# Cross-attention: the query bias by column-strip matmuls, and the last normalised rows stored ahead of the last keys and values

**Trace summary.** How to read it: one execution, slowest core, us unless ns; L and a number is a source line. 1 busy time by engine, 2 the same in 40 slices (tenths; PEclk the granted TensorE clock), 3 DMA queues, 4 the chain that set the end, 5 groups by cost and what they waited for, 6 DMA issues and landing times.

```text
span 2152.5 us, 56243 instructions
## 1 busy us (share of the span) xinstructions
PE 2123.1 (99%) x25034; PEld 610.7 (28%) x25034; DVE 1925.8 (89%) x1193; ACT 1801.6 (84%) x1923; POOL 17.3 (1%) x28
## 2 busy tenths in 40 slices
PE   7999999999999999999999999999999999999998
PEld 3544322222222222222222222222222222222222
DVE  2335599999999999999999999999999999999998
ACT  1212599999999999999999999999999999999995
POOL 0001000000000000000000000000000000000000
PEclk9999999999999999999999999999999999999999
DMA  8346624223422324223422333233422332232321
GB/s 288 118 149 225 177 73 104 77 77 89 124 67 82 93 74 103 83 72 104 109 82 71 101 95 92 62 84 91 120 77 75 94 96 81 68 85 79 97 55 51
DMA packets 202212, 212.33 MB, mean 99 GB/s; under 512 B 18791, under 2 KB 136175, under 8 KB 201965
## 3 DMA queue, kind: packets, MB, share of 16 engines
q1 hardware_dynamic: 199420, 208.16, 34.6%
q10 hardware_dynamic: 2544, 0.53, 0.1%
HBM read 170.38 MB, written 38.26 MB: 97 GB/s over the span
## 4 chain that ended last, share of the span: by engine, by line
PE 97%; DVE 1%; DMA 1%; issue 0%; SPq 0%; ACT 0%; POOL 0%; ACTq 0%; DVEq 0%
PE bank L1119 40%; PE bank L1131 37%; PE bank L1189 5%; PE bank L1151 5%; PE bank L1035 4%; PE bank L1046 4%; PE bank L1162 1%; PE bank L1015 1%; PE bank L1247 1%; DVE stats L1473 0%; PE bank L1174 0%; DVE arena L1491 0%; DMA x_normal<-arena 0%; DMA arena<-in_ctx_dram 0%; PE bank L988 0%
## 5 line engine op out<-in xcount | busy, mean ns | idle before, releaser
L1377 ACT ACTIVATE arena<-bank,shift 128x1024 f32<-128x1024 f32 x1600 | 1691.7, 1112 | 140.7 <-PE bank L1119 133.8
L1694 DVE TENSOR_TENSOR arena<-arena 128x2048 f32<-128x2048 f32 x736 | 1641.4, 2283 | 67.4 <-ACT arena L1377 65.6
L1119 PE MATMUL bank<-qs,ks 32*64 32x512 f32 x12800 | 920.8, 613 | 4.6 <-ACT arena L1377 4.0
L1131 PE MATMUL bank<-arena,vg 128*32 128x512 f32 x6400 | 853.3, 605 | 1.2 <-ACT arena L1377 1.2
L1131 PEld LDWEIGHTS bank<-arena,vg 128*32 128x32 f32 x6400 | 126.0, 108 | 652.1 <-ACT arena L1377 650.5
L1119 PEld LDWEIGHTS bank<-qs,ks 32*64 32x64 f32 x12800 | 205.7, 130 | 371.0 <-ACT arena L1377 228.1
L1189 PE MATMUL bank<-wp,arena 128*32 128x168 f32 (+2 forms) x2464 | 153.6, 321 | 0.0
L1151 PE MATMUL bank<-xt,wq 128*32 128x256 f32 (+2 forms) x2016 | 143.0, 355 | 0.0
L1189 PEld LDWEIGHTS bank<-wp,arena 128*32 128x32 f32 x2464 | 80.1, 110 | 184.3 <-issue 165.3
L1334 ACT ACTIVATE arena<-bank,bk_c 128x512 f32<-128x512 f32 (+1 forms) x28 | 18.0, 642 | 130.4 <-PE bank L1035 124.1
L1151 PEld LDWEIGHTS bank<-xt,wq 128*32 128x32 f32 x2016 | 65.5, 110 | 150.8 <-issue 132.9
(11 more groups left out here) (89 smaller groups left out, 394.8 us busy)
## 6 DMA issues: line engine op xcount, KB each, us to landing
ks<-k_full SPq DMA_DIRECT2D x160, 320.0 KB, 3.1
vg<-v_full SPq DMA_DIRECT2D x160, 320.0 KB, 3.8
p_b<-p_tails SPq DMA_DIRECT2D x128, 128.0 KB, 4.2
arena<-in_x_dram SPq DMA_DIRECT2D x15, 1024.0 KB, 9.8
q_full<-qs SPq DMA_DIRECT2D x32, 256.0 KB, 2.0
out_dram<-arena SPq DMA_DIRECT2D x32, 256.0 KB, 2.2
x_normal<-arena SPq DMA_DIRECT2D x7, 1024.0 KB, 7.6
xin<-x_normal SPq DMA_DIRECT2D x28, 256.0 KB, 10.3
```

The source lines that it names most:

```text
L1119: mm = nc.tensor.matmul(bank[out, 2 * (i % RING) + h % 2, :], ks[rows_of(h), keys], qs[rows_of(h), g, :], start=True, stop=True)
L1131: mm = nc.tensor.matmul(bank[rows_of(h), o_bank(u), :], vg[:, t, rows_of(h)], pt[t % PR][:, h, :], start=(t == 0), stop=False, skip_group_ ...
L1377: nc.scalar.activation(pt[t % PR][:, 2 * pair:2 * pair + 2, :], bank[:, first:first + 2, :], ACT.Exp, scale=SCALE, bias=shift[:, g:g + 1]) ...
L1694: nc.vector.tensor_tensor(a[:, :, :], (pt[t - 1] if k <= 2 else a)[:, :, :], pt[t % PR][:, :, :], ALU.add).then_inc(p_added, 1)
```

**Timings so far.**

| what | value |
| --- | --- |
| time, median of 3 runs | 2154.9 us (2151.96 to 2155.5) |
| the profiled execution | 2154.18 us, span 2152.5 us |
| busy share of PE, DVE, ACT | 99%, 89%, 84% |
| chain that ended last, PE's share | 97% |
| mean granted clock, whole span | 0.996 |
| granted clock, 60 to 80 us | 0.91 |
| two modulation-column matmuls (4 passes) in the chain, at 57.80 us | 0.34 us |
| in the chain at 243.87 us: scores, then weighted values, 8 passes each | 1.98 us, 1.86 us |
| the same later, 16 passes of scores, 8 of values, at 252.94 us | 1.12 us, 1.00 us |
| DMA share in 225:230, 230:235, 235:240 | 0.89, 1.02, 1.07 |
| issue of the last keys' store, of the last values' | 232.58 us, 233.00 us |
| first two tiles' exponentials done | 238.14 us |

**Reference program.**

```python
def _ada_ln(x, c, W_ss, b_ss):
    mu = jnp.mean(x, axis=-1, keepdims=True)
    var = jnp.mean((x - mu) ** 2, axis=-1, keepdims=True)
    h = (x - mu) / jnp.sqrt(var + EPS)
    ss = jax.nn.silu(c) @ W_ss + b_ss
    scale, bias = jnp.split(ss, 2, axis=-1)
    return (1.0 + scale)[:, None, :] * h + bias[:, None, :]
...
xq = _ada_ln(x_q, t_vec, Wss_q, bss_q)
xkv = _ada_ln(x_kv, t_vec, Wss_kv, bss_kv)
q = (xq @ Wq + bq).reshape(B, Lq, nh, dh)
kv = (xkv @ Wkv + bkv).reshape(B, Lkv, 2, nh, dh)
k = kv[:, :, 0]
v = kv[:, :, 1]
scores = jnp.einsum('bqhd,bkhd->bhqk', q, k) / jnp.sqrt(jnp.float32(dh))
attn = jax.nn.softmax(scores, axis=-1)
out = jnp.einsum('bhqk,bkhd->bqhd', attn, v).reshape(B, Lq, H)
return x_q + (out @ Wp + bp)
```

**Change tried.** The query bias was sixteen matmuls with a 128x128 block of `wq` as weights and one column of `mod` moving. Now the bias column of `mod` is copied 32 wide into `silu_w`, which serves as 128x32 weights, and `wq` moves in 128 columns; the four groups of 128 outputs go to the four strips of 32 PSUM rows. VectorE copies the 128x128 result to SBUF, and one matmul against columns of the identity turns it into the 128x4 form. That adds one job to the values' queue of PSUM banks. The store of block 7 of x moves ahead of the stores of the last keys and values.

```diff
-                    store_stage(7)
+                            store_stage(7)
                     stored(KB - 1)
...
-                    def query_bias():
+                    def query_bias_rows():
                         pe.wait_ge(wq_in, 16 * HG)
+                        pe.wait_ge(mod_wide, 1)
                         pe.wait_ge(v_taken, BIAS_JOB - 1)
-                        for m in range(NG):
-                            for k in range(FT):
-                                mm = nc.tensor.matmul(bank[:, 5 + 2 * (BIAS_JOB % 2), m:m + 1], wq[:, k, m * P:(m + 1) * P],
-                                                      mod[:, 0, FT + k:FT + k + 1], start=(k == 0), stop=(k == FT - 1))
+                        for k in range(FT):
+                            for c in range(HG):
+                                mm = nc.tensor.matmul(bank[rows_of(c), 5 + 2 * (BIAS_JOB % 2), 0:P], silu_w[:, k, :],
+                                                      wq[:, k, c * P:(c + 1) * P], start=(k == 0), stop=(k == FT - 1))
                         mm.then_inc(v_done, 1)
+
+                    def query_bias_columns():
+                        pe.wait_ge(v_taken, BIAS_JOB + 1)
+                        nc.tensor.matmul(bank[:, 5 + 2 * ((BIAS_JOB + 1) % 2), 0:NG], ss_row[:, 1, 0:P], ident[:, 0:P:DH],
+                                         start=True, stop=True).then_inc(v_done, 1)
...
+                            if s == 1 and i == 2:
+                                query_bias_columns()
                             if kind == "c" and (c < KB - 1 or i == 0):
                                 values(s, i)
...
                             if s == 1 and i == 1:
-                                query_bias()
+                                query_bias_rows()
...
                     def query_bias():
                         dve.wait_ge(v_done, BIAS_JOB + 1)
-                        nc.vector.tensor_tensor(bq_c[:, :], bank[:, 5 + 2 * (BIAS_JOB % 2), 0:NG], bq_in[:, :], ALU.add
+                        nc.vector.tensor_copy(ss_row[:, 1, 0:P], bank[:, 5 + 2 * (BIAS_JOB % 2), 0:P]).then_inc(v_taken, 1)
+                        dve.wait_ge(v_done, BIAS_JOB + 2)
+                        nc.vector.tensor_tensor(bq_c[:, :], bank[:, 5 + 2 * ((BIAS_JOB + 1) % 2), 0:NG], bq_in[:, :], ALU.add
                                                 ).then_inc(v_taken, 1)
...
                     modulation(0, v_before(1) - 1)
+                    dve.wait_ge(v_taken, v_before(1))
+                    nc.vector.tensor_copy(silu_w[:, :, :], mod[:, 0, FT:2 * FT].unsqueeze(2).broadcast_to([P, FT, DH])
+                                          ).then_inc(mod_wide, 1)
                     prepare(2)
```

More of the change, by code:

```diff
@@ L219, in attention @@
             wq_scaled = sem("wq_scaled")
+            mod_wide = sem("mod_wide")
             xs_in = [sem(f"xs_in{i}") for i in range(4)]
@@ L255, in v_before @@
                 kind, c = SEQ[s]
-                done = 2 + (2 if s >= 1 else 0) + (1 if s >= 2 else 0)
+                done = 2 + (2 if s >= 1 else 0) + (2 if s >= 2 else 0)
                 for k, n in SEQ[:s]:
@@ L262, in attention @@
             KQ_JOBS = FT * N_SEQ
-            V_JOBS = 2 + 2 + 1 + TPB * (KB - 1) + 2
+            V_JOBS = 2 + 2 + 2 + TPB * (KB - 1) + 2
             BIAS_JOB = v_before(1) + 2
             def v_job(s, j):
-                return v_before(s) + j + (1 if s == 1 and j >= 2 else 0)
+                return v_before(s) + j + (2 if s == 1 and j >= 2 else 0)
             OUT_CUTS = (0, 176, 344, QB)
@@ L1544, in take_values @@
                             n = v_job(s, j)
-                            if n == BIAS_JOB + 1:
+                            if n == BIAS_JOB + 2:
                                 query_bias()
```

**Estimate beforehand.** TensorE was taken to bound the kernel; 1.6 + 1.4 + 3.5 + 2.5 = 9.0 us saved, less half a microsecond for what slack eats, gave 2146.5 us, range 2142.5 to 2151.5.

**After the run.** New time over old: 0.9968, so close to no change.

The changed kernel takes 2146.8 us (median of 12 executions, 2144.6 to 2150.0) against 2154.9 us (2152.0 to 2156.6, 12) for the kernel before on the same chip: a ratio of 0.9968, 95% interval 0.9960 to 0.9975. That is 6.9 us by the ratio, 5.4 to 8.6 by its interval; the medians differ by 8.1 us. The profiled execution has a span of 2146.2 us (2152.5 before). The mean granted clock of the span is 0.998 (0.996).

A forecast was written before the change was run, and what follows sets the result against it.

The forecast's parts named there:

- terms for the bias: First part, query bias: about 1.6 us saved directly and another 1.4 us in the transposes behind it.
- terms for the store: Start of attention, last store of normalised rows: 3.5 us from landing earlier and 2.5 us from the clock dip.
- TensorE carries the chain in the first part: Projections of keys, values and first queries: TensorE carries nearly all waits; what it loses there is lost to the end.
- The bias itself: Query bias: passes from 3.47 to an estimated 1.5 us, plus 0.35 us for the column matmul; about 1.6 us saved.
- The clock behind the bias: Sixteen transposes behind the query bias: back from 3.13 to 1.75 us if TensorE no longer looks idle; 1.4 us saved.
- The store lands at about 239 us: Start of attention: store issued nearly 6 us earlier, landing one microsecond after ScalarE is free; 3.5 us saved.
- the clock dip: After ScalarE's 4.56 us wait at the start of attention: granted clock 0.52 costs some 2.5 us, mostly to go too.
- The rival, VectorE's additions out of step with TensorE: Attention: ScalarE waits for free buffers, each of 32 units loses 0.2 us, about 2160 us; chance of slower 0.05.

**Why the prediction was right, and where a step missed.**

The prediction said 2146.5 us, 2142.5 to 2151.5; measured were 2146.8 us. The direction and the main cause hold. Its terms for the bias were too small and its terms for the store too large, so that the time came out this near is partly luck: the forecast was 8.4 us of gain, and measured were 6.9 us by the ratio and, when both kernels were run again, 5.6.

**The main cause of the gain is the query bias, which TensorE now makes in a third of the time, and behind which its clock stays whole.** In the profiled executions the stretch from the start of the bias to the next values job became 3.92 us shorter: the bias matmuls went from 3.47 to 1.01 us, the transposes behind them from 3.13 to 1.90 us. With the bias alone changed the kernel gained 3.2 us, ratio 0.9985 (0.9976 to 0.9994); with the store alone moved it was 0.9998 (0.9989 to 1.0007).

Point by point:

- *TensorE carries the chain in the first part, so what it saves there reaches the end.* Right. The lead of 4.88 us behind the bias was still 4.80 us at the first exponentials, 155 us later, and with the bias alone ScalarE's wait at the third tile did not grow (4.35 us, 4.56 before).
- *The bias itself: 1.5 us for the strip passes and 0.35 us for the column matmul, 1.6 us saved.* Right in kind, too small: 1.01 and 0.12 us in the chain, 2.3 us saved. (The row behind the 0.35 us was of four passes; this matmul has two.) The estimate was drawn from the modulation rows with 256 columns (1.86 us) and allowed too little for half the columns; the column matmul's first weight load starts at 73.34 us, under the projection before it, which ends in the chain at 73.93. The old form took as long with 128 moving columns as with one (3.57 and 3.47 us), so the saving lies in the narrow weights or in the four strips; no run tells these two apart.
- *The clock behind the bias: once the passes of one moving column are gone, the transposes return from 3.13 to 1.75 us, 1.4 us saved.* Right, they took 1.90 us. When three rounds of the old bias were made, TensorE ran at half clock from 72 us to the end of them and the 96 passes took 16.65 us; with 128 columns moved behind the same weights they took 10.72 us at full clock (one execution each). In the original kernel the effect comes and goes: behind the old bias the half clock stood in two traces of three, worth 1.23 us in the transposes and 0.34 us behind them in the profiled pair. So the whole of it, 1.57 us, is there when the half clock is, and its mean is less.
- *The store lands at about 239 us, one microsecond after ScalarE is free: 3.5 us saved.* This step failed. Set against the first exponentials, the third tile's came 1.25 us earlier, not 3.5: the wait went from 4.56 to 3.31 us. Against the first exponentials the store was issued 5.8 us earlier, nearly the 6 that were said, but from issue to landing it took 10.61 us and not 6.08. The step itself counted 0.5 MB of keys and values that leave its way; at the 370 GB/s or so that the engines moved, these are worth 1.4 us, nearly what was measured, and put the landing at 241.2 us. The 239 us are over 2 us earlier than that and follow from no number that it gives. What was still ahead of the store held it up: when the next load of keys and values, 0.66 MB, was put behind it as well, the wait fell to 0.83 us and the kernel took 2141.9 us (one execution). Its span of 2140.2 us is 3.7 us shorter than that of the second trace of the changed kernel, which also had a whole clock up to this wait.
- *With the shorter wait the clock dip, 2.5 us, mostly goes.* This failed too. The dip's cost was sized well enough, although the forecast set eight passes of scores (1.98 us) against a row of sixteen (1.12 us): with the old store and 128 moving columns in the old bias those eight took 1.09 us at full clock. But it did not mostly go, and that it shrank because of the store is not shown. In the profiled pair the dip shrank by 1.15 us of time, from 3.4 to 1.7 us of withheld clock (one less the granted clock, times the length), and in a second trace of the changed kernel it was 1.7 us again. But with the store alone moved it was 3.4 us behind a wait of 3.22 us, and with 128 moving columns in the old bias and the old store it was 1.7 us behind one of 4.39 us. Only where the wait was 0.83 us did the clock stay whole.
- *The rival, VectorE's additions out of step with TensorE, 0.2 us a unit.* Did not happen: from the tail scores of unit 0 to the end the changed kernel lost 0.9 us in all, where 32 units at 0.2 us would be 6.4, and 0.66 of the 0.9 us lie in one gap of TensorE.

So the store's half of the forecast (6.0 us) was 3.6 us too high: 2.4 us were found in the profiled pair, and nothing clear of zero with the store alone. The bias's half (3.0 us) was 0.9 us too low. The profiled pair differs by 6.3 us, and 0.96 of that was there before the change acts. Much of what is gained is clock, which the forecast put at 3.9 us (1.4 and 2.5): over 22 executions before and 11 after, the mean granted clock rises from 0.9970 to 0.9986, worth up to 3.3 us of the 5.4 us between the mean times on that chip.

What stays open: the two parts alone come to 0.9983 together, both at once to 0.9968 and 0.9974. The intervals nearly bridge that, and the difference goes with the clock, which was higher with both parts (0.9985) than the parts alone would give (0.9979 and 0.9975, from 0.9972). Why the dip at the start of attention was 1.7 us in both traces of the changed kernel was not found out.

**What to carry to other kernels.**

Matmuls that move one column behind 128x128 weights were dear twice here: 32 passes took as long as with 128 columns, and TensorE could fall to half clock although the profile calls it busy. Make the long operand the moving one. Here a store's landing followed the bytes ahead of it, so count what is issued before it, and put first what the next engine waits for; bringing its issue forward by 6 us brought only 1.25 us. Where one kernel's executions differ by 4 us, read the mean granted clock of each before explaining a difference of 3.

**What the runs showed of the hardware.**

- 96 passes of one moving column behind 128x128 weights brought TensorE to 0.50 of its clock while it counted as wholly busy; with 128 columns it stayed at 1.00. At full clock the columns cost next to nothing: 32 passes took 3.47 us with one and 3.57 us with 128.
- The stretches at half clock vary from one execution to the next of an unchanged kernel. Between 20 and 40 us the clock was 0.91 in both traces of the kernel before and in the first one of the changed kernel, and 1.00 in that with the store alone moved and in the second one of the changed kernel, ahead of the places where the kernels differ. The withheld clock at the start of attention (one less the granted clock, times the length) was 1.7 us or 3.4 us, and none where the wait was 0.83 us.
- The time of an issue varies with what stands before it: the issue of the last keys' store took 1.32 us at 227.77 us, behind the big store (1.36 us with the store alone moved), and 0.38 us ahead of it, at 232.58 us in the kernel before and at 228.50 us with the bias alone changed. Why was not tested.
